# Loading the attention's first six quads, and the overflow edges, inside the degrees stage of a two-layer graph network

## The diff under test

The stage for the overflow edges is gone; its work is done inside the degrees stage, with buffers of its own and two banks of the degrees before they are zeroed. The rings that the attention loads into are allocated before the degrees; in that stage GpSimd fills their constant parts and gathers the rows of the first six quads, and SyncE loads their own rows and places. The attention's own loops begin their loads with quad 6. The stores of `dinv_rows` are awaited at the end of the attention instead of the end of the degrees. The indices are clamped to the valid range, since the gathers now run before the flag is known that chooses between this path and a general one. `dinv` is written over its logarithm instead of into a buffer of its own.

```diff
+AHEAD = 6
...
-                ch.done(dve.tensor_copy(e.oth_i[:, :], e.oth[:, :]))
+                ch.done(dve.tensor_scalar(e.oth_i[:, :], e.oth[:, :], 0.0, float(e.N - 1), ALU.max, ALU.min))
...
# in degrees: names
-        rows = sb("rows", [P, BANKS, STACK, NPB])
+        rows = log[:, :, :].rearrange("p i (t n) -> p i t n", t=STACK)
...
-        s_out = sem("s_out")
+        s_out = e.dinv_out
...
# GpSimd
             pool.memset(zeros[:, :], 0.0).then_inc(s_zero, 1)
+            pool.wait_ge(so_idx, 1)
+            pool.indirect_dma_start(ov_rows[:, 0, :], None, e.x[:, :],
+                                    bass.IndirectOffsetOnAxis(ap=ov_idx[:, 0:1], axis=0)).then_inc(so_rows, 16)
+            pool.indirect_dma_start(ov_rows[:, 1, :], None, e.x[:, :],
+                                    bass.IndirectOffsetOnAxis(ap=e.oth_i[:, NB:NB + 1], axis=0)).then_inc(so_rows, 16)
+
+            for s in range(AHEAD):
+                pool.memset(e.ahead.own[s][:, :, :], 0.0).then_inc(s_plain, 1)
+            for s in range(AHEAD):
+                pool.memset(e.ahead.x1r[s][:, :, D + 1:D + 3], 1.0).then_inc(s_plain, 1)
+                pool.memset(e.ahead.x1r[s][:, :, D + 3:R1], 0.0).then_inc(s_plain, 1)
+            for u in range(AHEAD):
+                for j in range(QUAD):
+                    b = u * QUAD + j
+                    pool.indirect_dma_start(e.ahead.dst_rows[u][:, j, :], None, e.x[:, :],
+                                            bass.IndirectOffsetOnAxis(ap=e.oth_i[:, b:b + 1], axis=0)).then_inc(e.ahead.d_rows[u], 16)
+            pool.wait_ge(so_rows, 32)
+            pool.wait_ge(s_plain, 3 * AHEAD)
...
# VectorE
+            dve.tensor_scalar(ov_idx[:, 0:1], e.ov_key[:, :], 0.0, float(e.N - 1), ALU.max, ALU.min).then_inc(so_idx, 1)
...
+            cut_into_integers(dve, ch, ov_quarter[:, :], e.ov_key[:, :], QUAD)
+            ch.done(dve.scalar_tensor_tensor(ov_place[:, :], ov_quarter[:, :], -float(QUAD), e.ov_key[:, :], ALU.mult, ALU.add))
+            ch.done(dve.tensor_scalar(e.ov_off[:, :], e.quad_start[:, :], 1.0 / QUAD, ov_quarter[:, 0:1], ALU.mult, ALU.subtract))
+            for j in range(QUAD):
+                dve.tensor_scalar(ov_mine[:, j:j + 1], ov_place[:, :], float(j), None, ALU.is_equal).then_inc(so_mine, 1)
+            dve.wait_ge(so_qkvc, 1)
+            ch.done(dve.tensor_tensor(ov_prod[:, :], ov_qkv[:, 0:D], ov_qkv[:, D:2 * D], ALU.mult))
+            ch.done(dve.tensor_reduce(ov_score[:, :], ov_prod[:, :].rearrange("p (h d) -> p h d", h=H), AX, ALU.add))
+            dve.tensor_scalar(ov_score[:, :], ov_score[:, :], LIMIT, -LIMIT, ALU.min, ALU.max).then_inc(so_clip, 1)
...
             dve.sem_inc(s_bad, 1)
 
+            dve.wait_ge(so_mine, QUAD)
+            dve.wait_ge(so_e, 1)
+            ch.done(dve.tensor_tensor(ov_sums[:, :, 0:DH], ov_qkv[:, 2 * D:3 * D].rearrange("p (h d) -> p h d", h=H),
+                                      ov_sums[:, :, DH:W].to_broadcast([P, H, DH]), ALU.mult))
+            for j in range(QUAD):
+                dve.tensor_scalar(e.ov_con[:, j, :, :], ov_sums[:, :, :], ov_mine[:, j:j + 1], None, ALU.mult).then_inc(so_mine, 1)
+            dve.wait_ge(so_mine, 2 * QUAD)
...
# TensorE
-            pe.wait_ge(s_zero, 1)
-            for i in range(5):
-                pe.matmul(bank[i][:, 0:QN], zeros[:, 0:P], zeros[:, :], start=True, stop=False, skip_group_check=True)
             pe.wait_ge(e.steps, done + 3)
...
             m.then_inc(s_turn, 1)
+
+            pe.wait_ge(so_rows, 32)
+            for k in range(2):
+                m = pe.transpose(bank[0][0:D, k * P:(k + 1) * P], ov_rows[:, k, :], e.ident[:, :])
+            m.then_inc(so_T, 1)
+            pe.wait_ge(so_Tc, 1)
+            pe.matmul(bank[1][:, 0:D], ov_rowsT[:, 0, :], e.q_w[:, :], start=True, stop=True)
+            pe.matmul(bank[1][:, D:3 * D], ov_rowsT[:, 1, :], e.kv_w[:, :], start=True, stop=True).then_inc(so_qkv, 1)
+            pe.wait_ge(so_qkvc, 1)
+            pe.wait_ge(s_zero, 1)
+            for i in range(5):
+                pe.matmul(bank[i][:, 0:QN], zeros[:, 0:P], zeros[:, :], start=True, stop=False, skip_group_check=True)
             pe.wait_ge(e.steps, USED)
...
# ScalarE
+            act.wait_ge(so_T, 1)
+            act.activation(ov_rowsT[:, :, :], bank[0][0:D, 0:2 * P].rearrange("p (a b) -> p a b", a=2), ACT.Copy).then_inc(so_Tc, 1)
+            act.wait_ge(so_qkv, 1)
+            act.activation(ov_qkv[:, :], bank[1][:, 0:3 * D], ACT.Copy).then_inc(so_qkvc, 1)
+            act.wait_ge(so_clip, 1)
+            act.activation(ov_sums[:, :, DH], ov_score[:, :], ACT.Exp).then_inc(so_e, 1)
             for i in range(BANKS):
                 act.wait_ge(s_cnt, i + 1)
                 act.activation(log[:, i, :], bank[i][:, 0:QN], ACT.Ln, bias=e.ones[:, 0:1]).then_inc(s_log, 1)
             for i in range(BANKS):
                 act.wait_ge(s_log, i + 1)
-                act.activation(rows[:, i, :, :], log[:, i, :].rearrange("p (t n) -> p t n", t=STACK), ACT.Exp, scale=-0.5).then_inc(s_rows, 1)
+                act.activation(log[:, i, :], log[:, i, :], ACT.Exp, scale=-0.5).then_inc(s_rows, 1)
...
# SyncE
             sp.wait_ge(s_place, 1)
             sp.dma_start(e.lo_rows.rearrange("(k q) n -> q k n", k=QUAD), places[:, :, :]).then_inc(s_lo_out, 16)
+            sp.wait_ge(s_plain, AHEAD)
+            for u in range(AHEAD):
+                sp.dma_start(e.ahead.own[u][:, :, :], e.x[u * QN:(u + 1) * QN, :].rearrange("(p j) d -> p j d", j=QUAD))\
+                  .then_inc(e.ahead.d_own[u], 16)
+            sp.wait_ge(s_lo_out, 16)
+            for u in range(AHEAD):
+                sp.dma_start(e.ahead.lo_b[u][:, :, :].rearrange("p j n -> p (j n)"),
+                             e.lo_rows.rearrange("(q j) n -> q (j n)", j=QUAD)[u:u + 1, :].to_broadcast([NPB, QUAD * P]))\
+                  .then_inc(e.ahead.d_own[u], 16)
             sp.wait_ge(s_rows, BANKS)
             n = NQ // PER
             for r in range(STACK):
@@ -835,8 +922,6 @@
                 sp.dma_start(to[0:n * PER].rearrange("(i t r) j p -> r j i t p", t=STACK, r=STACK)[r],
                              rows[32 * r:32 * r + QUAD, 0:n, :, :]).then_inc(s_out, 16)
                 sp.dma_start(to[n * PER + r], rows[32 * r:32 * r + QUAD, n, 0, :]).then_inc(s_out, 16)
-            sp.wait_ge(s_out, 16 * 2 * STACK)
-            sp.wait_ge(s_lo_out, 16)
# in attention: the block for the overflow edges and the buffers are removed
-        ov_con = sb("ov_con", [P, QUAD, H, W])
-        ov_off = sb("ov_off", [P, NQ])
...
-        with ExitStack() as c1:
...
-        RING = 6
-        dst_rows = [sb(f"dst_rows{i}", [P, QUAD, D]) for i in range(RING)]
-        own = [sb(f"own{i}", [NPB, QUAD, D]) for i in range(RING)]
-        lo_b = [sb(f"lo_b{i}", [NPB, QUAD, P], F16) for i in range(RING)]
+
+        dst_rows, own, lo_b, x1r = e.ahead.dst_rows, e.ahead.own, e.ahead.lo_b, e.ahead.x1r
+        d_rows, d_own, ov_con, ov_off = e.ahead.d_rows, e.ahead.d_own, e.ov_con, e.ov_off
...
+                if isinstance(u, int) and u < RING:
+                    return
...
-                sp.wait_ge(s_const, 3 * RING)
                 pipeline(sp, NQ, RING, [(1, load), (9, store)], 3)
                 for s in range(RING):
                     sp.wait_ge(d_out[s], 16 * len(range(s, NQ, RING)))
+            sp.wait_ge(e.dinv_out, 16 * 2 * QUAD)
+            for s in range(RING):
+                sp.wait_ge(d_own[s], 32)
+                sp.wait_ge(d_rows[s], 16 * QUAD)
...
-                for u in range(NQ):
+                for u in range(RING, NQ):
...
-                act.wait_ge(s_const, 3 * RING)
...
-                for s in range(RING):
-                    dve.memset(own[s][:, :, :], 0.0).then_inc(s_const, 1)
-                    dve.memset(x1r[s][:, :, D + 1:D + 3], 1.0).then_inc(s_const, 1)
-                    dve.memset(x1r[s][:, :, D + 3:R1], 0.0).then_inc(s_const, 1)
...
-                pe.wait_ge(s_const, 3 * RING)
...
+        with ExitStack() as c:
+            def near_sb(name, shape, dt=F32):
+                return c.enter_context(nc.sbuf_tensor(name, shape, dt))
+
+            e.ahead = Shared()
+            e.ahead.dst_rows = [sb(f"a_dst_rows{i}", [P, QUAD, D]) for i in range(AHEAD)]
+            e.ahead.own = [sb(f"a_own{i}", [NPB, QUAD, D]) for i in range(AHEAD)]
+            e.ahead.lo_b = [sb(f"a_lo_b{i}", [NPB, QUAD, P], F16) for i in range(AHEAD)]
+            e.ahead.x1r = [sb(f"a_x1r{i}", [NPB, QUAD, R1]) for i in range(AHEAD)]
+            e.ahead.d_rows = [sem(f"a_d_rows{i}") for i in range(AHEAD)]
+            e.ahead.d_own = [sem(f"a_d_own{i}") for i in range(AHEAD)]
+            degrees(nc, e)
+            attention(nc, e, e)
```

More of the change, by code:

```diff
@@ L664, in degrees @@
 def degrees(nc, e):
+    D, H, DH, R1 = e.D, e.H, e.DH, e.R1
+    W = DH + 1
     NB, NPB, NQ = e.NB, e.NPB, e.NQ
@@ L693, in degrees @@
         log = sb("log", [P, BANKS, QN])
```

(37 more changed lines are left out.)

## The program it belongs to

```python
# layer 0 (rows = src, cols = dst)
q = (x[rows] @ qW).reshape(e, 4, 24)
k = (x[cols] @ kW).reshape(e, 4, 24)
v = (x[cols] @ vW).reshape(e, 4, 24)
exp_s = exp(clip(einsum("ehd,ehd->eh", q, k), -10, 10))
norms = segment_sum(exp_s, rows, N)[rows]
res = segment_sum((exp_s / (norms + 1e-8))[:, :, None] * v, rows, N)
x1 = layernorm(x + (x + res))
# layer 1 (dinv = 1 / sqrt(degree of dst, self loop counted))
agg = segment_sum((x1 @ gW)[src] * (dinv[src] * dinv[dst])[:, None], dst, N)
out = layernorm(x1 + mish(agg + gb + x1 @ lW + lb))
```

## Where the time went without the edit

| | before |
|---|---|
| time, median of 3 | 1802.38 us (1800.99 to 1802.6) |
| the profiled execution: its own time | 1803.16 us |
| its span | 1801.4 us |
| mean granted TensorE clock | 0.969 |
| busy: TensorE / VectorE / ScalarE / GpSimd | 82% / 87% / 71% / 51% |
| indirect DMAs of the attention (L1015) | x464, 459.6 us busy, 990 ns each |

### One profiled run, no edit

The page is one execution under the profiler, slowest core; times in us unless marked ns, Lnnn a source line. Parts: engine busy times, 40 slices in busy tenths (PEclk is TensorE's granted clock), DMA queues, the critical chain, the costliest instruction groups (busy, mean ns, idle before and its releaser), DMA issues. The chain is left out here.

```text
span 1801.4 us, 50396 instructions
## 1 busy us (share of the span) xinstructions
PE 1474.2 (82%) x12068; PEld 1179.7 (65%) x12068; DVE 1560.0 (87%) x5930; ACT 1279.4 (71%) x3586; POOL 925.1 (51%) x952
## 2 busy tenths in 40 slices
PE   0699546999836999999999999758888888888884
PEld 0244233555435888888888888657777777777773
DVE  6877858999844999999999999949999999999996
ACT  0577405999723788888888888737788877777786
POOL 3000000000006777777777777367777777777771
PEclk9999999999977999999999999979999999999997
DMA  0000000000003554454444445335555555555552
GB/s 23 2 3 3 1 9 6 1 0 0 3 8 75 123 128 124 127 124 124 124 124 125 124 123 124 87 98 136 134 139 141 142 141 139 140 139 140 138 142 74
DMA packets 115146, 160.40 MB, mean 89 GB/s; under 512 B 25586, under 2 KB 99896, under 8 KB 115010
## 3 DMA queue, kind: packets, MB, share of 16 engines
q1 hardware_dynamic: 85116, 112.29, 21.5%
q0 software_dynamic: 29760, 46.72, 14.2%
q10 hardware_dynamic: 198, 0.60, 0.1%
HBM read 119.60 MB, written 39.92 MB: 89 GB/s over the span
## 5 line engine op out<-in xcount | busy, mean ns | idle before, releaser
L1015 POOL DMA_INDIRECT a_dst_rows<-in_x,src_oth_i x464 | 459.6, 990 | 150.2 <-issue 150.2
L1296 POOL DMA_INDIRECT c_rows<-x_rows,edge_src x464 | 448.5, 967 | 171.2 <-issue 170.9
L723 POOL MEMSET deg_zeros<- 128x432 f16 x1 | 0.5, 458 | 473.9 <-POOLq L361 473.9
L431 PE MATMUL src_pTab<-src_hot_b,src_hot_s 128*128 128x465 f16 x784 | 186.8, 361 | 11.8 <-ACT src_hot_s L452 9.0
L1449 PE MATMUL c_bank<-ident,c_own_s 108*96 108x108 f32 x928 | 112.7, 266 | 97.8 <-DVE c_hot L1375 52.8
L1452 PE MATMUL c_bank<-c_hot,c_rows 128*96 128x128 f32 (+3 forms) x928 | 184.4, 343 | 0.0
L452 ACT ACTIVATE src_hot_s<-src_slot,src_val_hi 128x128 f16<-128x128 f16 x294 | 115.2, 392 | 92.9 <-DVE src_slot L388 86.0
L1066 ACT ACTIVATE a_x1r<-a_hid,a_shift,a_rstd 108x96 f32<-108x96 f32 x464 | 177.6, 457 | 0.0
L1375 DVE TENSOR_SCALAR c_hot<-quad_rows,edge_rel,c_rows 128x188 f32<-128x188 f32 x464 | 151.6, 388 | 28.8 <-DMA c_rows<-x_rows,edge_src 21.9
L1449 PEld LDWEIGHTS c_bank<-ident,c_own_s 108*96 108x96 f32 x928 | 94.9, 166 | 118.4 <-issue 118.4
L1188 PE MATMUL a_pKV<-kv_w,a_dstT 96*128 96x192 f32 x928 | 171.1, 327 | 0.0
(11 more groups left out here) (272 smaller groups left out, 3979.6 us busy)
## 6 DMA issues: line engine op xcount, KB each, us to landing
x_rows<-a_x1r SPq DMA_DIRECT2D x115, 168.8 KB
c_own<-x_rows SPq DMA_DIRECT2D x115, 168.8 KB
c_dinvr<-dinv_rows SPq DMA_DIRECT2D x116, 162.0 KB
a_own<-in_x SPq DMA_DIRECT2D x115, 162.0 KB
out<-c_res SPq DMA_DIRECT2D x115, 162.0 KB
a_lo_b<-lo_rows SPq DMA_DIRECT2D x116, 108.0 KB
a_dst_rows<-in_x,src_oth_i POOLq DMA_INDIRECT x464
c_rows<-x_rows,edge_src POOLq DMA_INDIRECT x464
```

Source lines behind the costliest of these rows:

```text
L431: pe.matmul(pTab[part][:, 0:W], hot_s[:, s, k, part, :], hot_b[:, s, k, 0:W], start=first, stop=last, skip_group_check=True)
L1015: pool.indirect_dma_start(dst_rows[s][:, j, :], None, e.x[:, :], bass.IndirectOffsetOnAxis(ap=e.oth_i[:, b:b + 1], axis=0)).then_inc(d_row ...
L1296: pool.indirect_dma_start(rows[s][:, j, :], None, e.x1_rows[:, :], bass.IndirectOffsetOnAxis(ap=e.edge_src[:, b:b + 1], axis=0)).then_inc( ...
```

## A guess before measuring

The prediction took a stage boundary, with nothing heavy bounding it, as the place of the gain, and TensorE as bounding the attention. 24 us there plus about 1 us for the first quads gave 25 us: 1777.5 us, range 1771 to 1788.

## On the chip

Faster: a run takes 2.4% less time than it did.

The kernel after takes 1758.63 us (median of 4 runs, 1755.86 to 1762.85) against 1802.49 us before: ratio 0.976, 95% interval 0.974 to 0.978.

The account below looks back on a forecast made before the run.

Parts of the forecast that it names:

- the boundary between the stages: From the degrees stage to the attention: TensorE's first turn at 533 us instead of 557.3, 24 us earlier.
- TensorE bounds the attention, with the gathers close behind: In the attention: TensorE sets the pace, busy 516.7 of 530 us, with gathers at 1.30 us each.
- The steady attention keeps its pace, and the quads that are there early are worth about 1 us: In the attention: steady pace unchanged; first quads no longer arriving at GpSimd's pace gain about 1 us.
- The wait for the stores, the overflow stage, the constants and the first landing leave the path: Between degrees and attention: these four leave the path, so the first turn comes 24 us earlier.
- 24 gathers end near 527 us, and SyncE's stores end the stage: In the degrees stage: GpSimd's early gathers end near 527 us, before SyncE issues its last store at 531.1.
- the 2 us of the forecast: After the degrees stage: crossing to the next stage takes about 2 us, from 531.1 to a first turn at 533.
- its way to end slower: In the degrees stage: VectorE's one-hots slow gathers to 2.7 us, kernel about 1808 us; chance of over 0.2% slower 0.03.
- The overflow sums fit in waits: In the degrees stage: the overflow sums should fit in waits of TensorE and VectorE; no time was added.

## Review

### Why the prediction was right in direction and too small by 19 us

The main cause of the measured gain: before the change the attention was paced by GpSimd's gathers, not by TensorE, and the change takes 24 of 464 gathers out of it. With everything of the change but the early gathers the kernel took 1789.9 us, 13.6 us less than before (1803.5 in the runs beside it); the early gathers brought it from there to 1758.6 us, 31.3 us more. The forecast took nearly all of its 25 us from the boundary between the stages, so its direction was right by a gain that was there but was the smaller part.

Point by point:

- **"TensorE bounds the attention, with the gathers close behind": this is the step that failed.** It was read from TensorE's 516.7 busy us of 530 and from GpSimd's 405.6. But GpSimd's 409 gathers in those 530 us are one in every 1.296 us, 0.99 us of work and 0.30 us of a gap that is there ahead of every gather and ends for no semaphore. Counted so, GpSimd had no slack at all: four gathers are 5.18 us, exactly the pace of a quad. The prediction had read the 1.30 us a gather, and had not set four of them against the quad. TensorE was the one with idle time, and its turns waited for landings, while no gather waited for TensorE. With one gather of four left out of the kernel before, the pace fell from 5.19 to 4.96 us a quad and the time by 31.8 us to 1772.4 us, with nothing taken from TensorE; GpSimd then waited for TensorE.
- **"The steady attention keeps its pace, and the quads that are there early are worth about 1 us": wrong for the same reason.** The pace of quads 20 to 110 went from 5.19 to 4.96 us, and from the first turn to the last the attention took 26.6 us less. Behind the first six quads the gathers are 17 to 19 us ahead of the turns (from the end of a quad's last gather to its first turn), and this lead is used up slowly: 17.2 us at quad 10, 9.9 at quad 60, 3.5 at quad 110, and the attention has 116 quads. GpSimd still needs about 5.1 us a quad and TensorE 4.95, and the head start just covers the difference to the end. With 12 early gathers in place of 24 the lead was 3.2 us at quad 10, the pace 5.17 us, the time 1772.8 us. The last turn came 15.8 us earlier than without early gathers, against 31.3 us with 24.
- **"The wait for the stores, the overflow stage, the constants and the first landing leave the path": right.** With only the first three gone the attention's first gather came at 533.4 us instead of 547.5, and the kernel was 13.6 us faster, about as much as the start of the gathers moved (14.1 us). The first turn moved by 17.4 us, which the kernel did not gain: where the gathers set the pace, an earlier first turn is worth nothing by itself.
- **"24 gathers end near 527 us, and SyncE's stores end the stage": wrong by 8 us.** One gather took 11.3 us beside VectorE's one-hots, the last ended at 535.3, and the first turn came at 539.4 instead of 533. With 12 early gathers, which end long before, SyncE's last store did end the stage (532.2 us), and the first turn came at 533.9. Behind a last gather the crossing to the next stage was longer than the 2 us of the forecast: 4.1 us from its end to the first turn, here and in the kernel with float32 one-hots. The prediction had this mechanism as its way to end slower, but as 1.45 us more on each of the 24; it hit the one gather in flight. The last gather ended only 3.2 us behind SyncE's last store (532.1 us).
- **"The overflow sums fit in waits": right in the main.** The flag that the degrees stage works out last was written at 527.8 us instead of 526.6, and no other engine than GpSimd ended the stage late.

The sum, from the two profiles: the attention's first gather starts 6.2 us earlier (547.5 to 541.3); 24 gathers fewer at 1.25 us are 30.0 us; the 440 that both have follow each other at 1.275 instead of 1.298 us, 10.1 us. Less the 1.8 us by which the lead of the last quad is larger, this gives 44.5 us, and the spans differ by 44.5 us.

The third term was not isolated by a run. It lies in the gathers' own durations: what they take over 0.944 us adds up to 21.5 us before and 11.5 after. Gathers of over 1.15 us were 56 of these 440 before and 26 after, and 58 in the kernel with the early gathers put back. In the kernel before all 56 are the second or third gather of a quad. All of them begin within 0.3 us of VectorE's start of one of two operations that read two SBUF tiles, a sum (`a_hid<-a_own,a_hid`) or the one-hots of the attention (`a_hot<-iota,src_lo`); of the other 384 gathers 7 do. And 55 of the 56 end 0.81 to 0.83 us behind the end of that operation, whether it has 0.40 or 0.62 us to go as the gather begins (1.22 and 1.44 us long). So the length of these gathers goes with VectorE's operation. The likely reading is that a GpSimd that paces the others falls on the same VectorE operations in every quad, while one that runs ahead drifts past them; that part is argued, and no run took these operations away.

### What to carry to other kernels

A busy share is no measure of slack for an engine with a fixed gap ahead of each instruction: divide the stretch by the count, and compare that period, times the instructions of one step, with the pace of the step. Where two engines lie within a few per cent, as here, look for the one whose idle time ends for no semaphore while the other waits for it: it sets the pace. Work of that engine done ahead of the stage is then worth its full length (1.3 us for each of 12 and of 24 gathers here), as long as its buffers can hold the lead. A head start pays until the lead is used up. Here 3.9 us were left at the last quad, 1.8 us more than before, and TensorE no longer waited, so more early gathers should bring little; that was not tried.

### What the runs showed of the hardware

One indirect DMA of 128 rows costs GpSimd 0.94 us and a gap of 0.30 us, with nothing in its way. While VectorE ran a dense series of 108 `tensor_scalar` from SBUF to SBUF, in two kernels one gather was held for most of the series and ended 0.1 us behind its last operation: 11.3 us beside 13.8 us of float16 to float16, and 19.3 us beside 19.8 us of float32 to float16. The hold is not without gaps. Gathers that began in the first 1.4 us of the float16 series took 0.98 us each, and in the kernel with 12 early gathers the same series held two in turn, for 4.2 and 8.5 us, so that one got through in the middle. What let it through is not known. The Trainium skill, page "SBUF — State Buffer", section "Who interferes with whom", says that `tensor_scalar` can run in modes that take the port pair which VectorE shares with GpSimd, and that the other engine then blocks for the whole instruction. The traces agree that GpSimd blocks, with the numbers above; here the hold lasted over many instructions of about 0.2 us each.

TensorE's granted clock was 1.00 from 700 to 1080 us, both before and after (and in the three kernels in which early gathers were put back or attention gathers left out), so it has no part in the change of pace.
